# Both masks of an attention step ahead of the x transposes, and a rotation table built one operation per retention step

## What was changed

mask(1), with the wait of one step of layer 1 that stood before it, is moved from behind the x transposes and the wait for qT and kT to a place right behind mask(0). In the retention stage the six operations of layer 0's table are placed one behind each of the steps n = 4 to 9, and the wait for the whole table behind step 10. The table of layer 1 keeps its place and its operations.

```diff
             def rotation(l):
-                dve.wait_ge(attn_w_in, 16 * N_ATTN_W * (l + 1))
-                for w in range(2):
+                for k in range(6):
+                    rotation_part(l, k)
+                dve.wait_ge(tab_ready, l + 1)
+
+            def rotation_part(l, k):
+                w, part = divmod(k, 3)
+                if not k:
+                    dve.wait_ge(attn_w_in, 16 * N_ATTN_W * (l + 1))
+                if not part:
                     sc = qks_s[:, w, :].unsqueeze(1).to_broadcast([P, TILES, DH])
                     nc.vector.tensor_tensor(tab[:, :, 0, w, :], rot_s[:, :, 2 * w, :], sc, ALU.mult)
...
+                    return
+                a, b = ((0, 32), (32, 0))[part - 1]
+                sc = qks_s[:, w, b:b + 32].unsqueeze(1).to_broadcast([P, TILES, 32])
+                last = nc.vector.tensor_tensor(tab[:, :, 1, w, a:a + 32], rot_s[:, :, 2 * w + 1, a:a + 32], sc, ALU.mult)
+                if k == 5:
+                    last.then_inc(tab_ready, 1)
...
             for n in range(RET_LAST):
                 ret(n)
-                if n == 3:
-                    dve.wait_ge(tables_in, 16 * N_TABLES)
-                    rotation(0)
+                if 4 <= n < 10:
+                    if n == 4:
+                        dve.wait_ge(tables_in, 16 * N_TABLES)
+                    rotation_part(0, n - 4)
+                if n == 10:
+                    dve.wait_ge(tab_ready, 1)
...
                 mask(0)
+                if t.at(2) and t.layer:
+                    pe.wait_ge(stream, SEQS * (t.layer + 1))
+                mask(1)
                 if t.opens_pair():
...
                     last.then_inc(xT_done, 1)
                 if d.there():
                     pe.wait_ge(qkT_in, d.done(2))
-                if t.at(2) and t.layer:
-                    pe.wait_ge(stream, SEQS * (t.layer + 1))
-                mask(1)
                 scores()
```

## What the kernel has to compute

```python
q = l2norm(q) * qs
k = l2norm(k) * ksc
q, k = rotary_xpos(q, k)          # cos, sin and scale by position: the table
...
sim = jnp.einsum('bhwid,bhwjd->bhwij', bq, bk)
mask = (i < j) | (i > j + WINDOW) | (j == -1)
sim = jnp.where(mask, -jnp.finfo(sim.dtype).max, sim)
attn = jax.nn.softmax(sim, axis=-1)
```

## Baseline

| What | Value |
|---|---|
| median of 3 runs | 1398.65 us (1398.64 to 1401.6) |
| profiled execution, its span | 1400.99 us, 1399.0 us |
| busy: TensorE matmuls, ScalarE, VectorE, GpSimd | 96%, 84%, 78%, 74% |
| chain that ended last: TensorE, ScalarE, VectorE, issue | 67%, 17%, 6%, 5% |
| ScalarE idle before the eviction of pT (L749), until the transposes of the probabilities (L1736) | 63.1 us |
| idle before the x transposes (L1825) until ScalarE's eviction of the values (L807), matmul and weight-load records together | 35.1 us, 94 times |
| ScalarE's waits for the x transposes | 2.7 us, 3 times |

### One profiled run, no edit

How to read it: one execution, slowest core, us unless ns; L and a number is a source line. 1 busy time by engine, 2 the same in 40 slices (tenths; PEclk the granted TensorE clock), 3 DMA queues, 4 the chain that set the end, 5 groups by cost and what they waited for, 6 DMA issues and landing times.

```text
span 1399.0 us, 42260 instructions
## 1 busy us (share of the span) xinstructions
PE 1346.7 (96%) x14991; PEld 1088.9 (78%) x15023; DVE 1095.8 (78%) x3163; ACT 1177.7 (84%) x3845; POOL 1033.4 (74%) x971
## 2 busy tenths in 40 slices
PE   7999999999999999999999999999999999989997
PEld 6987777777777777778887777777777777778885
DVE  5868889898999888865547788888888888875666
ACT  5768998989899999985656999999999999985775
POOL 5867887888888888872324888888788887882675
PEclk9999999999999999999999999999999999999999
DMA  5101211111111111101001211111111111100112
GB/s 159 53 9 36 60 38 36 44 36 37 40 38 36 38 42 36 41 15 41 0 1 27 58 37 42 37 38 44 37 43 36 41 38 36 43 21 1 31 31 61
DMA packets 73903, 53.91 MB, mean 39 GB/s; under 512 B 40060, under 2 KB 58464, under 8 KB 73696
## 3 DMA queue, kind: packets, MB, share of 16 engines
q1 hardware_dynamic: 72016, 49.70, 14.7%
q10 hardware_dynamic: 1680, 1.52, 0.4%
HBM read 9.26 MB, written 4.19 MB: 10 GB/s over the span
## 4 chain that ended last, share of the span: by engine, by line
PE 67%; ACT 17%; DVE 6%; issue 5%; POOL 3%; DMA 2%; SPq 0%; DVEq 0%; ACTq 0%; POOLq 0%
PE ps L1724 11%; ACT prob L740 10%; PE ps L1884 9%; PE ps L1761 8%; PE ps L1736 8%; PE ps L1785 6%; PE ps L1803 5%; PE ps L1849 5%; PE ps L1904 5%; PE ps L1750 3%; ACT sq L758 2%; PE ps L1825 2%; ACT va L807 2%; DMA x<-in_x_dram 2%; DVE x L1148 1%
## 5 line engine op out<-in xcount | busy, mean ns | idle before, releaser
L740 ACT ACTIVATE prob<-ps,smax 128x128 f32<-128x128 f32 x1024 | 366.7, 394 | 11.1 <-DVE smax L1367 11.1
L1373 DVE TENSOR_TENSOR sT<-ps,tab 128x512 f32<-128x512 f32 x512 | 325.6, 677 | 39.1 <-ACT sq L758 38.7
L592 POOL TENSOR_TENSOR prob<-prob,rsum 128x512 f32<-128x512 f32 x256 | 266.7, 1042 | 117.1 <-DVE rsum L1359 117.1
L577 POOL TENSOR_TENSOR qk_sum<-sT 128x1024 f32<-128x1024 f32 x128 | 303.3, 2370 | 44.1 <-DVE sT L1373 28.6
L1724 PE MATMUL ps<-wqkv_hl,hT 128*128 128x512 f32 x1152 | 329.8, 412 | 0.3 <-DVE hT L1411 0.3
L585 POOL TENSOR_TENSOR qk_sum<-qk_sum,rn 128x512 f32<-128x512 f32 x256 | 262.0, 1045 | 42.4 <-DVE rn L1430 37.1
L740 ACT ACTIVATION_READ_ACCUMULATOR prob<-ps,smax 128x1 f32 x1024 | 239.9, 234 | 0.0
L1724 PEld LDWEIGHTS ps<-wqkv_hl,hT 128*128 128x128 f32 x1152 | 197.7, 189 | 29.1 <-issue 0.9
L1367 DVE TENSOR_REDUCE smax<-ps 128x4 f32<-128x512 f32 x256 | 174.3, 681 | 57.3 <-PE ps L1761 57.2
L749 ACT ACTIVATE pT<-ps 128x512 f32<-128x512 f32 x256 | 163.1, 637 | 63.6 <-PE ps L1736 63.1
L1736 PE MATMUL ps<-id_f,prob 128*128 128x128 f32 x1024 | 165.0, 284 | 9.2 <-POOL prob L592 5.3
(11 more groups left out here) (219 smaller groups left out, 2468.5 us busy)
## 6 DMA issues: line engine op xcount, KB each, us to landing
vb<-va SPq DMA_DIRECT2D x224, 128.0 KB, 2.3
x<-in_x_dram SPq DMA_DIRECT2D x16, 256.0 KB, 2.8
xpair<-xf SPq DMA_DIRECT2D x64, 64.0 KB
xpair<-xf SPq DMA_DIRECT2D x64, 63.5 KB
out_dram<-x SPq DMA_DIRECT2D x15, 256.0 KB, 2.3
wqkv_s<-in_wqkv_dram SPq DMA_DIRECT2D x1, 768.0 KB, 4.4
wqkv_s<-in_wqkv_dram ACTq DMA_DIRECT2D x1, 768.0 KB, 4.3
w_s<-in_w_dram SPq DMA_DIRECT2D x2, 341.0 KB
```

The lines of the kernel that those rows point to most:

```text
L577: nc.gpsimd.tensor_tensor(qk_sum[:, :, :], qk_c[:, :, :], qk_s[:, :, :], ALU.add).then_inc(summed, 1)
L592: nc.gpsimd.tensor_tensor(part, part, rsum[:, a * PAIRS:(a + 1) * PAIRS].unsqueeze(2).to_broadcast([P, PAIRS, P]), ALU.mult).then_inc(pn_r ...
L740: last = nc.scalar.activation(prob[:, j, :], ps[:, 3 + a, i * P:(i + 1) * P], ACT.Exp, bias=smax[:, j:j + 1], accum_out=psum_p[:, j:j + 1])
L1373: return nc.vector.tensor_tensor(dst[:, w, :].rearrange("p a (h d) -> p a h d", d=DH)[:, :, :, to:to + n], ps[:, w, :].rearrange("p a (h d ...
```

## Measured

New time over old: 0.9904, so faster.

The kernel after took 1386.31 us in the median against 1399.32 us before on the same chip: 13.0 us less, a ratio of 0.9904 with a 95% interval of 0.9888 to 0.992. The forecast was 1381 us with a range of 1374 to 1392. The profiled execution took 1387.31 us, its span 1385.3 us against 1399.0.

The account below looks back on a forecast made before the run. The prediction took TensorE's order and ScalarE's evictions to bind each other for nearly all of the attention stage. From 1398.65 us it took 16 for the masks and 1.5 for the table: 1381 us, range 1374 to 1392.

Parts of the forecast that it names:

- both masks would end inside the wait: Attention steps opening a pair: both masks in front end near 382.26, inside the existing wait; transposes still start at 382.31.
- two masks of 64 rows cost no more than one: Attention steps: two masks taking half the array's rows each seem to overlap, scores starting 0.33 us after the first.
- the gain would reach the end: Attention stage: the gain should carry, as ScalarE idles 63.1 us for the transposes and GpSimd and VectorE have idle time.
- 0.32 us for each of 64 steps: Attention steps opening a pair, 2 layers of 16 sequences with 2 pairs: 20 us at most, 16 us counted.
- the 128-row masks and the late work of VectorE in layer 0: Attention stage: named, with the turns between layers, as costing some of the 20 us, leaving 16 us.
- the table's term: Retention stage: the rotation's table holds VectorE 2.85 us behind the fourth step; spreading it was counted as 1.5 us.
- The other side: Attention steps: transposes wait for the second mask, 0.1 us or more late in 64 steps: 1405 us; slower 0.04.

## Review

### Why the prediction was right, and where its sum was off

**The main cause.** In every step that opens a pair, the second mask had stood alone between the x transposes and the scores, and cost TensorE 0.32 us (0.21 us in the first tile of a sequence) in steps whose length TensorE bounds for the most part (67% of the chain that ended last, 79% after). Moved ahead of the transposes, it lies in the wait until ScalarE has evicted the values, which is there anyway, and the way from the first mask to the scores fell from 1.07 to 0.75 us (from 1.17 to 0.95 in the first tile of a sequence). With the masks moved alone the kernel took 13.6 us less than the kernel before on the same chip (1387.23 against 1400.78), and with the table alone moved it took 1399.86 us in one execution, within 1 us of that median. The whole change brought 13.0 us (1386.31 against 1399.32).

**The wait hides it, not the neighbourhood.** The prediction said that both masks would end inside the wait and that the transposes would start no later. They start as late behind the first mask as before (378.59 to 378.98, 0.39 us; 381.93 to 382.31 in the kernel before, 0.38), and the scores stand 0.37 us behind them. With the two masks side by side behind the transposes, nothing was won: with 64-row masks 8.30 us per step as before, with 128-row masks 8.41 and not 8.20, and 4.9 us lost in all (1405.66 against 1400.78), because the first mask then left the wait as well. That two masks of 64 rows cost no more than one was right too (0.32 us for a pair). The Trainium skill's page "TensorE: Matmul & The Clock Gate", section "Why this matters for your kernels", states that matmuls on few rows that lie in distinct row groups run concurrently; this trace agrees with that 0.32 us. It was not needed for the gain: masks of 128 rows, each of which needs the whole array, fit into the wait as well (0.58 us from the first mask to the transposes, 0.59 before).

**The step was long enough for it to carry.** The prediction argued that the gain would reach the end because other engines had slack. In layer 1 it did without loss: 498.33 to 489.76 us, 8.57 us. In layer 0 it did not: 5.56 us.

**The term that was mis-sized: 0.32 us for each of 64 steps, 20 us, of which the prediction counted 16.** The masks alone brought 13.6 us. The prediction had named the 128-row masks and the late work of VectorE in layer 0 as costs, but had read neither in the trace. With the table's term too large as well, the measured time lies 5 us above the sum of 1381 us, and the range up to 1392 took that in. Two of the 64 steps, the first of each layer, form no scores. Of the other 62, the 32 for first tiles of a sequence hold 128-row masks and won 0.22 us, since the scores had stood 0.58 us behind the transposes there and not 0.69, and stand 0.37 us behind them now in either. The steps of both layers won 17.1 us and not 20. From these, 2.9 us were given back in eleven steps of layer 0. Ten of these were long because of VectorE's addition of 128x128 values for the last five retention sequences, which it does inside layer 0: where that addition starts behind GpSimd's 2.4 us sum, it stands until that ends (up to 2.25 us, against 0.28 where it starts ahead of the sum). GpSimd's sum does not start earlier against the x transposes (1.07 us behind them before, 1.09 after), so neither do the maxima of the scores and the scaling of q and k behind it, and TensorE waits for these 0.34 us longer. With the addition left out of both kernels those ten steps fell from as much as 9.2 to 7.6 us or less and gave nothing back, and layer 0 won 6.95 us. Of what is still missing to layer 1's 8.6 us, 1.46 us lie in four other steps, with a second operation held up in the same way (1.03 us for 128x4 values) as the likely cause, which was not tried; 0.20 us in the first step of layer 0 stay open.

**The table: 1.5 us forecast, 0.4 measured.** The error was to take VectorE alone for the limit of the fourth and fifth retention steps. GpSimd's split of the projection weights, 3.4 us, ends at nearly the same time; it had idled only 0.51 us for VectorE's scalars. With the table spread and the masks as before, GpSimd goes on without a gap and the first scores come 0.42 us earlier, counted from the third retention step. One table operation, moved beside that split, stood 1.92 us and not 0.41 to 0.45; GpSimd still went on without a gap there.

**The other side did not come.** The strongest way to a slower kernel was that the transposes would wait for the second mask. Against the first mask they start at most 0.04 us later in any of the 62 steps, and no later in the medians (0.39 and 0.38 us with 64-row masks, 0.59 and 0.58 with 128-row masks); ScalarE's wait for them is 2.7 us in all, as before.

### What to carry to other kernels

Look at what an in-order engine does between two waits: work whose inputs are ready belongs ahead of the wait that comes last anyway, and it is worth what it took where it stood, read there, for each kind of step by itself. When the bounding engine gets faster, the other engines' operations that are anchored to something else, here additions held up by GpSimd, give part of it back; read the longest of them against their shortest. Work taken off one engine was worth no more here than the idle time that another engine spent waiting for it: 0.42 us won of 2.85 us moved, where the other had idled 0.51.

### What the runs showed of the hardware

A VectorE operation with two inputs in SBUF can stand until GpSimd's operation ends: 128x128 additions took 0.27 to 2.25 us, a table operation 0.41 to 1.92 us, and one of 128x4 values 0.16 to 1.03 us, the long ones ending within 0.3 us of the end of a GpSimd operation beside them. Which of the two started first made the difference, in each of the two kernels: ten additions that started 0.06 to 0.07 us ahead of GpSimd's sum took 0.27 to 0.29 us, and the sum beside them 2.44 to 2.46 us; ten that started 0.27 to 0.90 us behind it took 1.61 to 2.25 us, and the sum 2.35 to 2.37. Reductions, statistics and operations with an input in PSUM were not held up: the rotation of 128x512 took 0.65 to 0.69 us throughout. The Trainium skill's page "SBUF — State Buffer", section "Who interferes with whom", states that a VectorE instruction with two SBUF inputs contends with a GpSimd instruction that reads SBUF, that this is an exclusive lock, and that the issue order decides who blocks; these traces agree, with 2.25 us beside a GpSimd sum of 2.37 us that had begun 0.27 us earlier and 0.27 us beside one that began 0.06 us later.

TensorE's granted clock fell to 0.62 and 0.52 in two stretches of 2 us in one trace, that is to about the lower of its two levels, 1.2 of 2.4 GHz, behind a stretch in which TensorE was busy for 2.42 of 4.00 us; behind the same stretch with the same 2.42 us it stayed at 1.00 in another. It cost 1.4 us: the lead over the kernel before shrank by that much there, and held where the clock stayed. Differences of that size between the whole times of single executions of this kernel are no evidence.
